# One load queue for the head of a two-layer graph-attention kernel, f1 rows through memory, statistics inside block 0

### What is the reference?

```python
h = jnp.maximum(_layernorm(x, axis=-1), 0.0)
# layer 1: its logits come from inlayer2, not from x
g = inlayer2 @ W.T + b
f1, f2 = g @ w1 + b1, g @ w2 + b2
logits = f1[:, None] + f2[None, :]
bias_mat = NEG_BIG * (1.0 - (adj > 0).astype(jnp.float32))
x = x + softmax(leaky_relu(logits, 0.01) + bias_mat, axis=-1) @ h
# layer 2: h = relu(layernorm(x)), two heads, softmax over the other axis; x = x + its result
```

### What does the change do?

SyncE loads everything in one queue: the four feature chunks, x's first two chunks, the first adjacency unit, then x2, unit 1, x3, units 2 and 3. The f columns come right behind the statistics of x's first half. Only chunk 0 of `f1bc0` is made by matmul; the f1 column is transposed into rows, written to memory, and read back broadcast to all partitions for the other seven blocks. The statistics of x's second half move into units 0 and 1 of block 0, the scale of it into units 1 and 2, and `apply_group(3)` into the start of block 0. The first value sum has 8 tiles in place of 12, the rest follows in 6 slices in place of 5. Eight warm-up matmuls are gone, and two edge operations instead of three stand ahead of block 0.

```diff
@@ -41,7 +41,7 @@
 SPLIT_LAG = 3
 LOW_LAG = 4
 SPARE = 260
-VSUM_A = 12
+VSUM_A = 8
 RING = 4
 ONE8 = 32.0
 CODE = 96.0
@@ -50,7 +50,6 @@
 SIGN_LEAD = (1, 2, 1)
 ROWS_BANK = 7
 VMAX = 31.0
-WARM = 8
 
 
 def gat_program(nc, x_d, adjT_d, adj_d, x2T_d, W_d, b_d, w12_d, b12_d,
...
@@ -973,12 +972,16 @@
             def feat_chunk(c):
                 sp.dma_start(featT[:, c * 1024:(c + 1) * 1024], x2T_d[:, c * 1024:(c + 1) * 1024]).then_inc(feat_in[c], 16)
 
-            feat_chunk(0)
-            feat_chunk(1)
+            def x_chunk(c):
+                sp.dma_start(x[:, 8 * c:8 * c + 8, :], x_t[:, 8 * c:8 * c + 8, :]).then_inc(x_in[c], 16)
+
+            for c in range(4):
+                feat_chunk(c)
             sp.dma_start(bcols[:, 0:1], b_d.unsqueeze(1)).then_inc(b_in, 16)
             sp.dma_start(b12[:, :], b12_d.partition_broadcast(P)).then_inc(b_in, 16)
-            feat_chunk(2)
-            feat_chunk(3)
+            x_chunk(0)
+            x_chunk(1)
+            load_unit(sp, L0, 0, 0, True)
             sp.dma_start(bcols[:, 1:2], pb1_d.unsqueeze(1)).then_inc(consts_in, 16)
             sp.dma_start(bcols[:, 2:3], pb2_d.unsqueeze(1)).then_inc(consts_in, 16)
             sp.wait_ge(a_clear, 1)
@@ -986,12 +989,11 @@
                 for r in range(2):
                     sp.dma_start(A[64 * hh:64 * hh + 64, 2 * r + hh:2 * r + hh + 1],
                                  a_d[hh, 64 * r:64 * r + 64].unsqueeze(1)).then_inc(A_in, 16)
-
-            for c in range(4):
-                sp.wait_ge(x_in[c], 16)
-                sp.wait_ge(feat_in[c], 16)
-            for g in range(RAW):
-                load_unit(sp, L0, 0, g, True)
+            x_chunk(2)
+            load_unit(sp, L0, 0, 1, True)
+            x_chunk(3)
+            load_unit(sp, L0, 0, 2, True)
+            load_unit(sp, L0, 0, 3, True)
 
             def loads0():
                 for g in range(RAW, NG):
@@ -1111,8 +1113,6 @@
 
         @block.scalar
         def _(act):
-            for c in range(4):
-                act.dma_start(x[:, 8 * c:8 * c + 8, :], x_t[:, 8 * c:8 * c + 8, :]).then_inc(x_in[c], 16)
             act.dma_start(W1, W1_d).then_inc(consts_in, 16)
             act.dma_start(W2, W2_d).then_inc(consts_in, 16)
             act.dma_start(rhs1[:, 0:D], W3T_d).then_inc(consts_in, 16)
@@ -1135,35 +1135,39 @@
                 nc.scalar.activation(f1bc0[:, c * IB:(c + 1) * IB], bank[4 + c % 4][:, :], ACT.Identity,
                                      bias=pc[:, 0:1]).then_inc(fbc_act, 1)
 
-            for a in range(4):
-                apply_group(a)
+            apply_group(0)
+            apply_group(1)
             act.wait_ge(pc_ready, 1)
-            for c in range(3):
-                f1_evac(c)
+            f1_evac(0)
+            act.wait_ge(fbc_act, 1)
+            act.wait_ge(L0["stat"], 1)
+            scalar_signs(act, 0, 0, True, 0, 2)
+            act.wait_ge(row_mm, 1)
+            nc.scalar.activation(fT[0:T, :], bank[7][0:T, 0:P], ACT.Copy).then_inc(row_mm, 1)
+            act.wait_ge(row_mm, 2)
+            act.dma_start(f1_rows[0:T, :], fT[0:T, :]).then_inc(row_out, 16)
             scalar_weights(act, L0)
+            scalar_signs(act, 0, 0, True, 2, G)
+            apply_group(2)
 
             def first0():
-                act.wait_ge(fbc_act, 1)
-                scalar_signs(act, 0, 0, True, 0, 2)
                 scalar_split(act, L0, 0)
-                scalar_signs(act, 0, 0, True, 2, G)
-                f1_evac(4)
-                f1_evac(6)
                 act.wait_ge(vsum_half, 1)
                 nc.scalar.activation(vsum[:, 0:D + 1], bank[3][:, 0:D + 1], ACT.Copy).then_inc(vsum_half, 1)
                 scalar_split(act, L0, 1)
-                apply_group(4)
+                apply_group(3)
+                act.wait_ge(row_out, 16)
+                act.dma_start(f1bc0[:, IB:N], f1_rows.rearrange("t p -> (t p)")[IB:N].partition_broadcast(P)).then_inc(row_in, 16)
                 for g in range(1, NG):
                     scalar_unit(act, 0, g, True)
-                    if g + 4 < NG:
-                        apply_group(g + 4)
+                    if g + 3 < NG:
+                        apply_group(g + 3)
                     if g + 1 < NG:
                         scalar_split(act, L0, g + 1)
 
             def others0():
 
-                act.wait_ge(fbc_act, 5)
-                act.wait_ge(fbc_dve, 3)
+                act.wait_ge(row_in, 16)
 
             def factored0():
 
@@ -1172,8 +1176,9 @@
                     scalar_evac(act, L0, NB - 1, k)
 
             def general0():
-                for a in range(4, NG):
+                for a in range(3, NG):
                     apply_group(a)
+                act.wait_ge(row_out, 16)
                 general_scalar(act, L0)
 
             branch(act, L0, factored0, general0)
@@ -1255,6 +1260,8 @@
             link(nc.vector.tensor_copy(pv[:, 0:2], bank[0][:, 0:2]))
             nc.vector.tensor_scalar(pvb[:, :], ones[:, :], pv[:, 0:1], None, ALU.mult).then_inc(pv_ready, 1)
 
+            frow0 = ft[1][:, :, :].rearrange("p h t -> p (h t)")[:, 0:T]
+
             def norm_scale(c):
 
                 dve.wait_ge(L0["ln0"]["rstd_done"], c + 1)
@@ -1262,18 +1269,24 @@
                 nc.vector.scalar_tensor_tensor(out=nmr[:, q4], in0=bag[:, q4, 0], scalar=-1.0, in1=rstd[:, q4],
                                                op0=ALU.mult, op1=ALU.mult).then_inc(L0["ln0"]["norm_done"], 1)
 
-            for c in range(4):
+            def stats0(c):
+
                 dve.wait_ge(x_in[c], 16)
                 nc.vector.memset(pause[:, :], 0.0)
                 ln_stats(L0["ln0"], c, T // 4, at=c * T // 4)
+
+            def var0(c):
+
                 ln_mean(dve, L0["ln0"], T // 4, c + 1, at=c * T // 4)
                 ln_var(dve, L0["ln0"], T // 4, c + 1, at=c * T // 4)
-                if c == 0:
-
-                    dve.wait_ge(b_in, 16 * 2)
-                    nc.vector.tensor_scalar(bb[:, 0, :], ones[:, :], bcols[:, 0:1], None, ALU.mult).then_inc(bb_ready, 1)
-                if c >= 1:
-                    norm_scale(c - 1)
+
+            stats0(0)
+            var0(0)
+            dve.wait_ge(b_in, 16 * 2)
+            nc.vector.tensor_scalar(bb[:, 0, :], ones[:, :], bcols[:, 0:1], None, ALU.mult).then_inc(bb_ready, 1)
+            stats0(1)
+            norm_scale(0)
+            var0(1)
             dve.wait_ge(pv_mm, 2)
             nc.vector.tensor_tensor(pc[:, 0:2], bank[1][:, 0:2], b12[:, :], ALU.add).then_inc(pc_ready, 1)
             dve.wait_ge(pc_ready, 1)
@@ -1285,26 +1298,20 @@
             last.then_inc(fc_ready, 1)
             dve.wait_ge(fc_ready, 1)
             vector_range(link, L0)
-            norm_scale(3)
+            nc.vector.tensor_scalar(frow0, fc[:, :, 0], 1.0, None, ALU.mult).then_inc(fc_ready, 1)
+            norm_scale(1)
+            vector_edge(dve, L0, 0, 0, True)
             vector_max(link, L0)
             vector_weights(link, L0)
+            vector_flag(link, L0)
+            vector_scale(L0)
+            vector_product(dve, L0, 0)
             dve.wait_ge(consts_in, 16 * 6)
             nc.vector.tensor_tensor(w3sq, rhs1[:, 0:D], rhs1[:, 0:D], ALU.mult)
             for k in (1, 2):
                 last = nc.vector.tensor_scalar(bb[:, k, :], ones[:, :], bcols[:, k:k + 1], None, ALU.mult)
             last.then_inc(bb_ready, 1)
-            vector_flag(link, L0)
-            vector_scale(L0)
-
-            def f1_evac(c):
-
-                dve.wait_ge(fbc_mm, c + 1)
-                nc.vector.tensor_scalar(f1bc0[:, c * IB:(c + 1) * IB], bank[4 + c % 4][:, :], pc[:, 0:1], None,
-                                        ALU.add).then_inc(fbc_dve, 1)
-
-            f1_evac(3)
-            for g in range(3):
-                vector_edge(dve, L0, 0, g, True)
+            vector_edge(dve, L0, 0, 1, True)
             dve.wait_ge(pv_mm, 3)
             nc.vector.tensor_copy(rhs1[:, D:D + 4], bank[0][:, 2:6])
             nc.vector.tensor_copy(pc[:, 2:6], bank[1][:, 2:6])
@@ -1347,18 +1354,25 @@
 
             def first0():
 
-                vector_product(dve, L0, 0)
                 vector_product(dve, L0, 1)
-                f1_evac(5)
-                f1_evac(7)
                 for g in range(NG):
                     vector_low(dve, L0, g)
                     vector_pos(dve, L0, 0, g, True)
-                    if g + 3 < NG:
-                        vector_edge(dve, L0, 0, g + 3, True, 16 if g + 3 >= RING else None)
+                    if g + 2 < NG:
+                        vector_edge(dve, L0, 0, g + 2, True, 16 if g + 2 >= RING else None)
                     vector_neg(dve, L0, 0, g)
+                    if g == 0:
+                        stats0(2)
                     if g + 2 < NG:
                         vector_product(dve, L0, g + 2)
+                    if g == 0:
+                        var0(2)
+                    if g == 1:
+                        norm_scale(2)
```

(43 more changed lines are left out.)

### What did one profiled run look like?

How to read it: one execution, slowest core, us unless ns; L and a number is a source line. 1 busy time by engine, 2 the same in 40 slices (tenths; PEclk the granted TensorE clock), 3 DMA queues, 4 the chain that set the end, 5 groups by cost and what they waited for, 6 DMA issues and landing times. The chain is left out here.

```text
span 559.3 us, 16160 instructions
## 1 busy us (share of the span) xinstructions
PE 521.2 (93%) x6482; PEld 477.8 (85%) x6482; DVE 494.5 (88%) x903; ACT 434.9 (78%) x617; POOL 22.8 (4%) x28
## 2 busy tenths in 40 slices
PE   5769999999999999999964999999999999999994
PEld 4448888888888888888853998999999999999994
DVE  4799999999999999999569999999999979799883
ACT  0769996777868695956268999999898979799850
POOL 1300001010101010101010000000000000000000
PEclk9889999999999999999995999999999999999998
DMA  8998599999999999995414653544555365636010
GB/s 277 302 358 269 173 330 405 356 356 352 392 343 386 324 407 352 398 338 215 152 40 124 218 190 115 187 155 120 185 152 180 134 200 150 227 116 190 3 40 21
DMA packets 73423, 129.09 MB, mean 231 GB/s; under 512 B 6616, under 2 KB 14488, under 8 KB 73368
## 3 DMA queue, kind: packets, MB, share of 16 engines
q1 hardware_dynamic: 68632, 125.95, 64.8%
q10 hardware_dynamic: 4736, 2.36, 1.6%
HBM read 109.38 MB, written 18.91 MB: 229 GB/s over the span
## 5 line engine op out<-in xcount | busy, mean ns | idle before, releaser
L431 PE MATMUL banks<-xy,mask 128*128 128x130 f16 x4096 | 245.5, 220 | 1.6 <-DVE mask L412 1.6
L431 PEld LDWEIGHTS banks<-xy,mask 128*128 128x128 fp8e4 x4096 | 242.6, 98 | 2.1 <-DVE mask L412 1.5
L460 PE MATMUL banks<-xy,mask 128*128 128x258 f16 x2048 | 232.2, 274 | 4.9 <-DVE mask L368 4.3
L460 PEld LDWEIGHTS banks<-xy,mask 128*128 128x128 fp8e4 x2048 | 200.0, 98 | 36.2 <-issue 5.5
L300 ACT ACTIVATE sign<-edge,nfc 128x1024 int8<-128x1024 f32 x201 | 211.8, 1136 | 0.0
L267 ACT ACTIVATE sign<-f1bc,nfc 128x512 int8 (+1 forms) x256 | 160.6, 718 | 0.0
L350 DVE TENSOR_SCALAR edge<-raw 128x2048 uint8<-128x2048 int32 x64 | 78.0, 1221 | 0.2 <-issue 0.2
L489 ACT ACTIVATE tb<-banks,uvcur 128x258 f32<-128x258 f32 x32 | 15.1, 472 | 57.8 <-PE banks L460 57.8
L360 DVE SCALAR_TENSOR_TENSOR mask<-edge,sign 128x512 int32<-128x512 int32 x64 | 43.6, 681 | 1.9 <-ACT sign L267 0.8
L368 DVE SCALAR_TENSOR_TENSOR mask<-edge,mask 128x512 int32<-128x512 int32 x64 | 43.8, 684 | 0.1
L397 DVE TENSOR_SCALAR sign<-edge,nfc 128x1024 int8<-128x1024 f32 x55 | 40.8, 743 | 0.0
(11 more groups left out here) (140 smaller groups left out, 277.5 us busy)
## 6 DMA issues: line engine op xcount, KB each, us to landing
raw<-in_adjT SPq DMA_DIRECT2D x64, 1024.0 KB, 7.4
codes<-edge SPq DMA_DIRECT2D x64, 256.0 KB, 7.4
f1bc<-codes SPq DMA_DIRECT2D x32, 512.0 KB, 3.6
featT<-codes SPq DMA_DIRECT2D x32, 512.0 KB, 3.6
edge<-f_rows SPq DMA_DIRECT2D x8, 512.0 KB, 4.8
x<-in_x ACTq DMA_DIRECT2D x4, 512.0 KB, 11.2
featT<-in_inlayer2T SPq DMA_DIRECT2D x4, 512.0 KB, 8.1
result<-x SPq DMA_DIRECT2D x3, 512.0 KB, 5.1
```

The lines of the kernel that those rows point to most:

```text
L431: mm = nc.tensor.matmul(bank[k][:, 130 * kind:130 * kind + 130], mask1(g, kind)[:, c], v[:, G * g + j, hh, kind, :, :], start=False, stop= ...
L460: mm = nc.tensor.matmul(sums(L, k, 0)[kind], mask_of(L, g, kind, 0)[:, c], v[:, t, 0, kind, :, :], start=begin, stop=end)
```

### How fast was the old version?

| | |
|---|---|
| time, median of 3 runs | 562.8 us (562.7 to 563.23) |
| the profiled execution: time, span | 561.06 us, 559.3 us |
| TensorE matmul busy | 521.2 us (93%) |
| VectorE, ScalarE busy | 494.5 us (88%), 434.9 us (78%) |
| DMA, first four slices of 14 us | 277, 302, 358, 269 GB/s |
| x loads, ScalarE's queue | 4 of 512 KB, 11.2 us from issue to landing |
| feature loads, SyncE's queue | 4 of 512 KB, 8.1 us |

### Did it help?

Change in run time: +0.9%.

The changed kernel takes 567.23 us (median of 13 runs, 565.2 to 569.55); the kernel before 562.7 us in the same comparison. The ratio is 1.009, with a 95% interval of 1.0076 to 1.0104: slower by 0.9%, 4.5 us between the medians. Forecast were 563.7 us and at most 566.5.

What follows compares the result with a forecast made beforehand. ScalarE and VectorE were taken to feed TensorE in block 0, TensorE itself full only from unit 4 and in all later blocks; -0.3 + 0.75 + 0.5 = +0.9 us gave 563.7 us, range 561.0 to 566.5.

Steps and rivals of the forecast that it cites:

- The distance inside block 0: Layer 1's block 0: first mask matmul near 32.5 us, mask of unit 2 at about 47.9 us.
- the early start that was counted on the other side: Head of layer 1: first mask matmul near 32.5 us, 6 us earlier than the 38.82 us before.
- f near 16.5 us, the first mask matmul near 32.5: Head: features and x's first half in by roughly 13 us, f columns from 20.62 to near 16.5 us, mask matmuls 6 us earlier.
- The rest is given back inside block 0: Units 0 to 2: about 2.5 us of statistics and an apply awaiting the third scale give back most of the 6 us.
- -0.3 us: Block 0, sum's first term: unit 5 at 62.8 us, about where TensorE began it before.
- The clock in block 0: TensorE's gaps around units 1 and 2 may hold its clock at the lower level for longer, some 0.5 us.
- One more slice of the value sum: Block 0, from unit 5 on: TensorE has one more slice of the sum, +0.75 us.
- The way to the other side that was named, 560.3 us: Data 2 us earlier or unit 2 not held by the late scale: 2 to 3 us kept; chance of faster 0.27.

### Why was the prediction wrong?

The forecast was a small loss, 563.7 us with at most 566.5; the time is 567.23 us against 562.7 before, slower by 0.9%. The sign was right, but by 0.9 us only and with a chance of 0.45 for "slower". The distance inside block 0 (the first 512 columns of layer 1, in eight units of 32 mask matmuls, numbered from 0) was near right too. The size was not, because the early start that was counted on the other side did not come.

**The main cause of the outcome is two orders of instructions.** In the head, VectorE's broadcast of the bias column stands behind the statistics of x's first chunk, and TensorE needs it in the middle of the f columns. In block 0, ScalarE's apply of value group 4 stands ahead of unit 2's split and signs and needs a scale that VectorE now makes in unit 1. With the broadcast alone put ahead of the statistics the changed kernel took 564.32 us; with the applies alone one unit later 564.45 us; with both 561.76 us against 561.53 for the kernel before them, a ratio of 1.0001 (0.9992 to 1.0011). The gains are 2.9 and 2.8 us alone and 5.5 together, so they add up, and together they are the whole net loss. They are differences from 567.23 us, which was measured in another comparison; by the ratios to the kernel before they are 2.4 and 3.0 us, and 5.0 together.

**"f near 16.5 us, the first mask matmul near 32.5" is the step that failed.** f came at 22.25 us and the first mask matmul at 38.62 us: 0.2 us earlier than before, not 6. The step counted bytes, features and x's first half by 13 us, and those came about then: x's first chunk was first read at 13.59 us. What stood between the data and f was missed, in two parts.

The larger part is the wait in the middle of the columns. The first half of the columns ended at 13.3 us; the bias broadcast, behind the statistics of a chunk that now loads behind 2 MB of features, came at 16.02 us; TensorE went on at 16.45 us, and the second half took 5.45 us where it had taken 3.82 before. In the kernel before, the first chunk of x had been read at 6.36 us and the broadcast (11.16 us) stood well ahead of its use. With the broadcast moved, f came at 18.93 us and the first mask matmul at 35.57 us, 3 us earlier.

The other part stayed with the broadcast moved: f was still 2.4 us behind the forecast of 16.5. There TensorE was done with the columns at 16.83 us, but VectorE computed the statistics of x's first two chunks from 13.60 to 18.7 us, and f stands behind them in its order. Two groups at about 2.5 us each behind an arrival at 13 us make 18 us already. This part is read from the trace; no run moved f ahead of the statistics. From f to the first mask matmul the forecast (16.0 us) fits the measured 16.4.

That moving x from ScalarE's queue to SyncE's only orders the loads shows in the first read of x, 6.36 us before and 13.59 us after. It added no bandwidth: from 8 to 12 us 342 GB/s before and 352 after, from 4 to 8 us 353 and 264. This agrees with the Trainium skill, DMA: Bandwidth & Descriptors, "Issuing engines are not separate DMA queues", by which both queues run on the same 16 DMA engines and interleave.

**"The rest is given back inside block 0" was right, and near in size.** Forecast were 15.4 us from the first mask matmul to the mask of unit 2 (32.5 to 47.9), with the late scale holding ScalarE; measured were 15.56 us to unit 2's first matmul (38.62 to 54.18), against 10.6 us before. ScalarE stood still for 4.40 us until the scale at 46.38 us. With the statistics of x's second half put back ahead of block 0 the distance was 11.1 us and the kernel took 564.91 us. But block 0 began at 38.6 us and not at 32.5, and so the term "-0.3 us" (unit 5 at 62.8 us, about where it was before) became +6.1: unit 5 began at 69.22 us against 63.11.

**The clock in block 0 was under-sized.** The term was 0.5 us. Unit 2 took 5.37 us, behind a gap of 3.91 us, in place of 3.74, 1.6 us more; the granted clock from 54 to 58 us was 0.69. With the applies one unit later the gap was 2.30 us, the unit took 3.74 us, and that is contained in the 2.8 us. With both orders changed the gap was 2.30 us too, and the unit took 5.35 us, so the gap in front alone does not set this cost, and it was not tried alone. One more slice of the value sum, forecast at 0.75 us, shows as a last unit that starts 4.47 us behind the one before it, where before two units took 7.31 us together: 0.8 us. That one is read from the trace and was not tried alone.

**The way to the other side that was named, 560.3 us, did not open even with both orders changed.** The first mask matmul then came at 35.41 us, 3.4 us ahead of before, and the time was 561.76 us, no gain: unit 2 began at 49.35 us, as before (49.4). With the statistics of x's second half left out as well, the time was 560.08 us, so those statistics on VectorE in units 0 and 1 take 1.7 us of what an early start could give. That the rest of it goes to TensorE's lower clock and the extra slice is likely from the traces and was not shown. A start at 32.5 us was reached in no run.

**The warm-up matmuls that the change removed are not the cause.** With them back the kernel took 567.92 us, and the second half of the columns 6.56 us.

A profiled execution and the median of its kernel agree to 1.6 us, not better: that of the kernel before took 561.06 us against a median of 562.7. Totals here are from timed runs, places from the traces.

### What carries over to other kernels?

When loads are reordered so that one chain may start early, follow that chain instruction by instruction through every engine's program order: an operation that never mattered (a bias broadcast placed behind a load that used to land first) becomes the one that is waited for. Count, too, the work that stands between the arrival of the data and the result: 5 us of statistics here. When work is deferred into a loop, look not only at whether its engine has room but at what its consumer has queued behind the wait: an engine that works through its instructions in order holds everything after it (ScalarE stood still for 4.40 us here), and moving the consumer by one unit here gave 2.8 us. An early start is worth only what the feeding engines can sustain afterwards: with both orders changed the first mask matmul came 3.4 us early, and the time was that of before.

### What did the runs show of the hardware that was not expected?

Warm-up matmuls ahead of a gap did not protect TensorE's granted clock. In the changed kernel the engine stood idle from 13.3 to 16.4 us with the clock at 1.00 (2.4 GHz), and then got 0.70 on average over 16.5 to 22.2 us. With eight more matmuls at the start, ahead of the same gap, the clock over 16.5 to 22.2 us was 0.50 (1.2 GHz), lower than without them. The second half of the f columns took, in the kernels with this gap and without it:

| kernel | idle of TensorE before it | it took |
|---|---|---|
| the changed kernel | 3.18 us | 5.45 us |
| applies one unit later | 3.42 us | 5.45 us |
| eight warm-up matmuls | 3.44 us | 6.56 us |
| statistics ahead of block 0 | 2.56 us | 3.82 us |
| bias broadcast moved | none | 3.82 us |

In these profiles it was slower behind three of the gaps and not behind the fourth. Why the eight matmuls made it worse and not equal was not settled; one profile shows it. Executions of one and the same kernel differed too: of the changed kernel's 13 the fastest (565.2 us) had a mean granted clock of 0.974, the slowest (569.55 us) 0.956.

Closing that gap did not keep the clock up later in the head. From 30 to 34 us it stood at 0.50 in the changed kernel, where TensorE had been busy 0.34 of the 4 us before and was busy 3.39 of these 4; with the broadcast moved it stood at 0.50 as well, behind 0.91 of 3.8 us and 2.50 of 4 us. In the kernel before, TensorE was busy all of the 4 us from 26 to 30 us, and the clock from 30 to 34 us was 1.00.

The Trainium skill, TensorE: Matmul & The Clock Gate, "What's actually happening", says that a gate sets the clock by how busy the array has recently been, with two states; the traces agree on both levels.

The same 32 mask matmuls took 3.74 us at the full clock and 5.2 to 6.6 us where it was lower for all or part of them. A stall upstream can thus be paid twice: the wait for the mask (3.91 us ahead of unit 2 in the changed kernel) and the slower unit behind it (1.6 us). It is not always so: behind 2.30 us of idle unit 2 took 3.74 us in one kernel and 5.35 us in another, and behind 3.06 us unit 1 took 3.73 us with the broadcast moved. The idle just before a unit is no measure of its clock; each of these is one profile.
